# Third layer's attention: exponentials taken by ScalarE straight from PSUM, one per head, without VectorE's shift of the scores

## Chip, cores and metric

The kernel runs on one core of a Trainium2 chip. The metric is the time of one execution on the device in microseconds (us); lower is better. The engines are TensorE (PE; PEld are its weight loads), VectorE (DVE), ScalarE (ACT), GpSimd (POOL) and SyncE (SP).

## What is computed

Four transformer layers run one after the other on x, 8 batches of 256 rows of 256 numbers, with a context of 8 x 64 x 256. The change touches the last of them, which the code calls the third (they are counted from 0, and the names end in 3). It has two cross-attentions, one after the other, and an MLP:

```python
def _cross_attention(q_in, kv_in, wq, bq, wk, bk, wv, bv, wo, bo, bias_k, bias_v):
    qh = (q_in @ wq + bq).reshape(b, q_len, H, K)
    kh = (kv_in @ wk + bk).reshape(b, t, H, K)
    vh = (kv_in @ wv + bv).reshape(b, t, H, K)
    kh = jnp.concatenate([kh, jnp.broadcast_to(bias_k, (b, 1, H, K))], axis=1)
    vh = jnp.concatenate([vh, jnp.broadcast_to(bias_v, (b, 1, H, K))], axis=1)
    scale = jnp.sqrt(jnp.asarray(K, q_in.dtype))
    logits = jnp.einsum('bqhk,bthk->bhqt', qh, kh) / scale
    weights = jax.nn.softmax(logits, axis=-1)
    ctx = jnp.einsum('bhqt,bthk->bqhk', weights, vh).reshape(b, q_len, H * K)
    return ctx @ wo + bo
```

with H = 16 heads of K = 128 and t = 64 keys, to which one bias key per head is added; its input is a layer norm of x, and its output is added to x. Everything is float32.

## The kernel before, in words

For each attention the kernel first folds the heads' weights and the context into two tables (`heads_of`): g3 holds, for each batch, the keys already multiplied by the query weights, v3 the values already multiplied by the output weights, both with the bias key subtracted. So the score of the bias key is 0 for every row, and its exponential is that of minus the row's maximum.

Then `attend(a)` runs over 16 tiles of 128 rows, two for each batch; tile k of batch i is written (i, k), and k may run on past 1 into the following batches. The work on one tile:

- VectorE takes the layer norm's statistics (`stats`) and, after GpSimd's root (`root3`), normalises the rows (`normed`).
- TensorE turns the rows (`turn_normed`), ScalarE copies them to SBUF (`normed`), and TensorE makes the scores of all 16 heads, 128 x 1024, in two PSUM banks (`scores`). Two pairs of banks alternate.
- VectorE (`shifted`, lines 1908 to 1917) takes each head's maximum over its 64 keys with the sign turned (L1913), takes its minimum with 0 because of the bias key and puts it into column 64 of the head's row in p3 (L1915), and adds it to the scores, from PSUM into p3 (L1916).
- ScalarE (`weights`, line 1511) takes the exponential of the whole of p3 in place, 128 x 16 x 65 = 128x1040, with the scale as a constant (L1513; recorded as L1203, the helper `exp`).
- VectorE sums each head's 65 columns and inverts (`inverse`, L1923 and L1924). GpSimd multiplies the weights (`weights`, L2199).
- TensorE turns the weights in two halves (`turn`, L1148), ScalarE copies each half (`copied`, recorded as L1200, tile pT), and TensorE multiplies them with v3 (`rows_out`, L1157). VectorE adds the residual (`residual`, L1929).

Each engine runs its own program in order, and semaphores carry the hand-overs. On all engines the step of tile k in `batch` makes tile k+2's scores, exponential and sum beside the products of tile k. VectorE's order in a step is `stats(k+4)`, `shifted(k+2)`, `normed(k+4)`, `inverse(k+2)`, `residual(k)`; ScalarE's is `copied(k)`, `normed(k+3)`, `weights(k+2)`; TensorE's is `scores(k+2)`, `turn(k)`, `turn_normed(k+3)`, `rows_out(k)`. Before the first step, VectorE runs `shifted` and `inverse` of tile 0 and then of tile 1, ScalarE the exponentials of both.

In the second attention (a = 1) the list `feed` adds work of the following MLP to the last eight steps: on VectorE the layer norm of four tiles (`mlp_normed`, tiles stm, mvm, hnm) and the splitting of weights (tiles wa_low, xp_high, wb), on ScalarE copies of the turned rows (tile xc, ahead of `weights(k+2)`) and of weights (tile wa_high, behind it), on GpSimd roots and splits, on TensorE one turn a step.

The lines of ScalarE's work and of VectorE's before the change:

```python
def weights(i, k):                                   # ScalarE
    wait(D3t["shifted"], i, k)
    exp(p3[k % 2][:, :, :], p3[k % 2][:, :, :], scale=SCALE3).then_inc(A3["weights"].sem, 1)

def inverse(i, k):                                   # VectorE
    t = k % 2
    wait(A3["weights"], i, k)
    wait(G3["weights"], i, k - 2)
    own3("sum", i, k, v.tensor_reduce(sm3[t][:, :], p3[t][:, :, :], X, ALU.add))
    v.reciprocal(sm3[t][:, :], sm3[t][:, :]).then_inc(D3t["inverse"].sem, 1)
```

Of the kernel before, what the change touches and what calls it, by code (L numbers as in the profile page):

```python
# [35 lines left out]
P = 128  # L36
# [111 lines left out]
def build(nc, io, out):  # L148
    ctx = ExitStack()
    with ctx:  # L150
# [244 lines left out]
        E3 = tallies("attn_pe", own_pe, normed=2, scores=2, turned_a=2, turned_b=2, out=2)  # L395
        D3t = tallies("attn_dve", own_dve, stats=2, mean=2, eps=2, normed=2, max=2, floor=2, shifted=2, sum=2, inverse=2, rows=2)
        A3 = tallies("attn_act", own_act, normed=2, weights=2, copied_a=2, copied_b=2)
# [223 lines left out]
        def _(pe):  # L621
# [488 lines left out]
            def attend(a):  # L1110
# [19 lines left out]
                def scores(i, k):  # L1130
                    t, b = k % 2, i + k // 2
                    wait(A3["normed"], i, k)
                    wait(D3t["shifted"], i, k - 2)
                    for c in range(2):
                        for kt in range(KT):
                            last = mm(ps[:, 2 * t + c, :], hT[t][:, kt, :], g3[:, kt, bass.ds(b, 1), c * 512:(c + 1) * 512],  # L1136
                                      start=kt == 0, stop=kt == KT - 1)
                    last.then_inc(E3["scores"].sem, 1)
# [48 lines left out]
            for a in range(2):  # L1187
# [5 lines left out]
                attend(a)  # L1193
            pe.wait_ge(D3t["shifted"].sem, attn_end(D3t["shifted"], 1))
            mlp_products(1, m3)

        @block.scalar
        def _(act):
# [303 lines left out]
            def attend(a):  # L1502
# [7 lines left out]

                def weights(i, k):
                    wait(D3t["shifted"], i, k)
                    exp(p3[k % 2][:, :, :], p3[k % 2][:, :, :], scale=SCALE3).then_inc(A3["weights"].sem, 1)  # L1513

# [42 lines left out]
        def _(dve):  # L1557
# [324 lines left out]
            def attend(a):  # L1882
# [25 lines left out]
                def shifted(i, k):  # L1908

                    t = k % 2  # L1910
                    wait(E3["scores"], i, k)
                    sc = ps[:, 2 * t:2 * t + 2, :].rearrange("p c (h k) -> p (c h) k", k=SC)
                    own3("max", i, k, v.tensor_reduce(mx3[t][:, :], sc, X, ALU.max, negate=True))  # L1913
                    wait(G3["weights"], i, k - 2)
                    own3("floor", i, k, v.tensor_scalar(p3[t][:, :, SC], mx3[t][:, :], 0.0, None, ALU.min))  # L1915
                    v.tensor_tensor(p3[t][:, :, 0:SC], sc, p3[t][:, :, SC:SC + 1].broadcast_to([P, H3, SC]), ALU.add  # L1916
                                    ).then_inc(D3t["shifted"].sem, 1)

# [412 lines left out]
```

## Time and profile before

| what | value |
|---|---|
| median of 3 runs | 1161.15 us (1156.08 to 1161.51) |
| profiled execution | 1152.22 us, span 1150.4 us |
| TensorE busy | 1050.4 us, 91% of the span |
| VectorE busy | 738.7 us, 64% |
| ScalarE busy | 597.7 us, 52% |
| GpSimd busy | 444.1 us, 39% |

The span runs from the first to the last instruction of the profiled execution. In the trace, times are microseconds from the start of the span; "mean ns of one" is a single instruction's duration. A pair of brackets after an instruction gives the idle time of its engine before it and what ended it. Instructions that overlap their neighbours on the same engine are each counted whole. The first attention of the third layer takes about 664 to 802 us, the second about 900 to 1046 us. In the chain of waits, "issue" is time in which an engine waited for nothing that the profile shows.

### The profile page before, as it was taken

To read this page: it belongs to the slowest core of one execution; us is meant where nothing else is said; L and a number is where in the kernel's file an instruction comes from. 1 tells how busy PE (TensorE), PEld (TensorE's weight loads), DVE (VectorE), ACT (ScalarE), POOL (GpSimd) and SP (SyncE) were. 2 spreads that over 40 slices of the span, in tenths; PEclk is the share of its full clock that TensorE was granted. 3 is DMA by queue.
4 is the path that set the end of the run, shared out by engine and by line. 5 is a ranking of instruction groups with operands and counts; after the bars stand their busy time and mean duration, and the time that the engine had idled before them with its cause. 6 is when DMAs were issued, how large, how long until landed. Compare 5 with 4: busy or idle time off the path is not lost.

```text
span 1150.4 us, 18495 instructions
## 1 busy us (share of the span) xinstructions
PE 1050.4 (91%) x6532; PEld 765.4 (67%) x6532; DVE 738.7 (64%) x1494; ACT 597.7 (52%) x1101; POOL 444.1 (39%) x432
## 2 busy tenths in 40 slices
PE   5998977799999869999999989998999899989998
PEld 3776755456665536777678856666888567657777
DVE  5787743567677644356488876663888766774453
ACT  1687763266665644456378732322688333335443
POOL 3778866344331013113044433333444243334331
PEclk9999989899999999999999999999899999999999
DMA  8100006877765110100022300000221100000000
GB/s 298 29 1 2 1 3 117 123 101 106 106 109 64 64 49 1 65 1 19 12 82 93 102 1 1 1 1 1 91 94 56 73 1 1 1 1 1 19 28 28
DMA packets 37153, 55.95 MB, mean 49 GB/s; under 512 B 12551, under 2 KB 29511, under 8 KB 34759
## 3 DMA queue, kind: packets, MB, share of 16 engines
q1 hardware_dynamic: 34854, 53.99, 21.0%
q8 instruction: 53, 0.87, 0.3%
q10 hardware_dynamic: 2208, 0.79, 0.3%
q14 instruction: 38, 0.30, 0.1%
HBM read 45.34 MB, written 9.18 MB: 47 GB/s over the span
## 4 chain that ended last, share of the span: by engine, by line
PE 67%; DVE 9%; POOL 9%; issue 5%; ACT 5%; SPq 2%; DMA 2%; POOLq 0%; ACTq 0%; DVEq 0%
PE ps L1157 9%; PE ps L1041 7%; PE ps L1136 7%; PE ps L1008 5%; PE ps L938 5%; PE ps L833 4%; PE ps L1052 4%; PE ps L1062 4%; POOL p L2027 3%; PE ps L737 3%; PE ps L800 3%; PE ps L1009 2%; PE ps L814 2%; ACT pT L1200 2%; PE ps L852 1%
## 5 line engine op out<-in xcount | busy, mean ns | idle before, releaser
L1200 ACT ACTIVATE pT<-ps 128x512 f32<-128x512 f32 (+1 forms) x144 | 73.8, 557 | 160.0 <-PE ps L1148 123.6
L1681 DVE TENSOR_REDUCE nm<-ps 128x1 f32<-128x320 f32 x256 | 114.3, 485 | 53.4 <-PE ps L800 50.8
L1157 PE MATMUL ps<-v,pT 128*128 128x256 f32 x512 | 122.6, 392 | 10.7 <-ACT pT L1200 4.7
L2154 POOL TENSOR_TENSOR wl<-bun_m,wh 128x512 fp32r<-128x512 f32 x64 | 80.0, 1252 | 116.6 <-ACT wh L1200 116.6
L2199 POOL TENSOR_TENSOR pn<-p,sm 128x1024 f32<-128x1024 f32 x32 | 60.8, 1901 | 154.9 <-DVE sm L1924 154.9
L1157 PEld LDWEIGHTS ps<-v,pT 128*128 128x128 f32 x512 | 96.4, 194 | 30.5 <-ACT pT L1200 14.5
L1136 PE MATMUL ps<-g,hT 128*128 128x512 f32 x256 | 115.2, 593 | 1.2 <-DVE p L1916 1.2
L1203 ACT ACTIVATE p<-p 128x1024 f32<-128x1024 f32 (+1 forms) x64 | 68.4, 1069 | 63.7 <-DVE p L1916 55.4
L1008 PE MATMUL ps<-wb,hid_high 128*128 128x512 f32 x256 | 96.6, 416 | 0.0
L1203 ACT ACTIVATE pT<-ps 128x512 f32<-128x512 f32 x160 | 85.3, 607 | 15.5 <-PE ps L814 15.3
L800 PE MATMUL ps<-ks,qs 97*128 97x320 bf16 x256 | 71.2, 310 | 15.1 <-DVE nm L1681 7.9
L1136 PEld LDWEIGHTS ps<-g,hT 128*128 128x128 f32 x256 | 48.3, 190 | 50.1 <-issue 48.7
L1009 PE MATMUL ps<-wb,hid_low 128*128 128x256 f32 x256 | 71.7, 280 | 0.0
L1790 DVE TENSOR_TENSOR hid_low<-hidf,hid_high 128x512 fp32r<-128x512 f32 x64 | 49.0, 773 | 35.3 <-ACT hid_high L1200 35.1
L1416 ACT ACTIVATE hidf<-ps,vec 128x512 f32<-128x512 f32 x64 | 44.0, 688 | 52.0 <-PE ps L938 44.7
L2027 POOL TENSOR_TENSOR p<-p,mx 128x1024 f32<-128x1024 f32 x32 | 60.9, 1904 | 8.9 <-DVE mx L1628 8.9
L1913 DVE TENSOR_REDUCE mx<-ps 128x16 f32<-128x1024 f32 x32 | 38.9, 1217 | 35.4 <-PE ps L1136 35.4
L2174 POOL TENSOR_TENSOR xbm<-xr,row 128x256 f32<-128x256 f32 x32 | 24.4, 764 | 94.9 <-DVE xr L1808 94.2
L1923 DVE TENSOR_REDUCE sm<-p 128x16 f32<-128x1040 f32 x32 | 39.5, 1235 | 28.9 <-ACT p L1203 28.9
L1008 PEld LDWEIGHTS ps<-wb,hid_high 128*128 128x128 f32 x256 | 48.1, 188 | 13.9 <-issue 4.1
L800 PEld LDWEIGHTS ps<-ks,qs 97*128 97x128 bf16 x256 | 23.2, 97 | 48.6 <-DVE nm L1681 25.1
L833 PE MATMUL ps<-pT,vt 128*32 128x256 f32 x768 | 48.1, 383 | 2.2 <-ACT oT L1200 2.2
(225 smaller groups left out, 2608.9 us busy)
## 6 DMA issues: line engine op xcount, KB each, us to landing
bun_m<-in_heads SPq DMA_DIRECT2D x32, 515.0 KB, 3.5
ks<-k_parts SPq DMA_DIRECT2D x48, 160.0 KB
qs<-q_parts SPq DMA_DIRECT2D x48, 128.0 KB
q_parts<-qp SPq DMA_DIRECT2D x8, 384.0 KB, 9.2
k_parts<-kp SPq DMA_DIRECT2D x8, 384.0 KB, 7.6
w<-in_w SPq DMA_DIRECT2D x2, 1024.0 KB, 7.0
xr<-in_x SPq DMA_DIRECT2D x1, 2048.0 KB, 20.7
out<-xr SPq DMA_DIRECT2D x16, 128.0 KB, 1.7
```

Source lines behind the costliest of these rows:

```text
L800: mm(ps[:, u % 2, 0:KEYS1], qs1[i % 3][0:MASK_ROW + 1, h, t * P:(t + 1) * P], ks1[i % 3][0:MASK_ROW + 1, h, :], start=True, stop=True).the ...
L833: last = mm(ps[32 * j:32 * j + 32, 5, 0:S], vt1[i % 2][:, c, h, :], p, start=c == 0, stop=c == 2)
L1008: mm(ps[:, 2 + t, :], high, w["wb"][:, f, :, :].rearrange("p c d -> p (c d)"), start=f == 0, stop=False)
L1009: last = mm(ps[:, 2 + t, 0:D], low, w["wb"][:, f, 0, :], start=False, stop=f == FT - 1)
L1041: last = mm(ps[:, bank, :], head_weights(m, a)["w" + name[0]][:, kt, :], cp3[b][:, kt, :], start=n == 0 and kt == 0, stop=n == len(PARTS) ...
L1136: last = mm(ps[:, 2 * t + c, :], hT[t][:, kt, :], g3[:, kt, bass.ds(b, 1), c * 512:(c + 1) * 512], start=kt == 0, stop=kt == KT - 1)
L1157: last = mm(o, pT3[half][:, n, :], v3[:, bass.ds(i, 1), 4 * half + n, :], start=half == 0 and n == 0, stop=half == 1 and n == 3)
L1200: return nc.scalar.activation(o, x, ACT.Identity, bias=bias, scale=scale)
L1203: return nc.scalar.activation(o, x, ACT.Exp, bias=bias, scale=scale)
L1681: v.tensor_reduce(nm1[i % 2][:, t, h:h + 1], ps[:, u % 2, 0:KEYS1], X, ALU.max, negate=True).then_inc(D1t["maxima"].sem, 1)
L2027: g.tensor_tensor(p, p, mx0[u][:, :].unsqueeze(2).broadcast_to([P, H0 // 2, SC]), ALU.subtract).then_inc(G0s["shifted"].sem, 1)
L2154: g.tensor_tensor(wl3[m % 2][:, cols], bun[m % BUNS][:, cols], wh3[m % 2][:, cols].bitcast(F32), ALU.subtract).then_inc(GH["low"].sem, 1)
```

## The change

VectorE no longer adds the shift. After the maximum it makes one small instruction that takes the minimum with 0 and multiplies by the scale, in place in mx3. ScalarE reads the scores from PSUM head by head: 16 exponentials of 128x64, each with its head's column of mx3 as bias, and one of 128x16 for the bias key's column of p3. The waits move with the readers: TensorE may write a pair of banks again when ScalarE's exponentials of two tiles earlier are done (before: when VectorE's shift was done), ScalarE waits for GpSimd to have read p3 two tiles earlier (before: VectorE waited for it), and VectorE's maximum waits for the exponentials of two tiles earlier, which read the same mx3.

```diff
                 def scores(i, k):
                     t, b = k % 2, i + k // 2
                     wait(A3["normed"], i, k)
-                    wait(D3t["shifted"], i, k - 2)
+                    wait(A3["weights"], i, k - 2)
...
-            pe.wait_ge(D3t["shifted"].sem, attn_end(D3t["shifted"], 1))
+            pe.wait_ge(A3["weights"].sem, attn_end(A3["weights"], 1))
             mlp_products(1, m3)
...
                 def weights(i, k):
+                    t = k % 2
                     wait(D3t["shifted"], i, k)
-                    exp(p3[k % 2][:, :, :], p3[k % 2][:, :, :], scale=SCALE3).then_inc(A3["weights"].sem, 1)
+                    wait(G3["weights"], i, k - 2)
+                    for h in range(H3):
+                        exp(p3[t][:, h, 0:SC], ps[:, 2 * t + h // 8, h % 8 * SC:(h % 8 + 1) * SC], mx3[t][:, h:h + 1], SCALE3)
+                    exp(p3[t][:, :, SC], mx3[t][:, :]).then_inc(A3["weights"].sem, 1)
...
                     sc = ps[:, 2 * t:2 * t + 2, :].rearrange("p c (h k) -> p (c h) k", k=SC)
+                    wait(A3["weights"], i, k - 2)
                     own3("max", i, k, v.tensor_reduce(mx3[t][:, :], sc, X, ALU.max, negate=True))
-                    wait(G3["weights"], i, k - 2)
-                    own3("floor", i, k, v.tensor_scalar(p3[t][:, :, SC], mx3[t][:, :], 0.0, None, ALU.min))
-                    v.tensor_tensor(p3[t][:, :, 0:SC], sc, p3[t][:, :, SC:SC + 1].broadcast_to([P, H3, SC]), ALU.add
-                                    ).then_inc(D3t["shifted"].sem, 1)
+                    v.tensor_scalar(mx3[t][:, :], mx3[t][:, :], 0.0, SCALE3, ALU.min, ALU.mult).then_inc(D3t["shifted"].sem, 1)
```

ScalarE's program at the start of an attention, from the copy of the third tile's turned rows on (tile hT; pT are the copies of turned weights), before:

```order
L1200 ACTIVATE hT_0<-ps 128x256
L1203 ACTIVATE p3_0<-p3_0 128x1040
L1203 ACTIVATE p3_1<-p3_1 128x1040
L1200 ACTIVATE pT3_0<-ps 128x512
L1200 ACTIVATE pT3_1<-ps 128x512
```

and with the change:

```order
L1200 ACTIVATE hT_0<-ps 128x256
L1203 ACTIVATE p3_0<-ps,mx3_0 128x64 x16
L1203 ACTIVATE p3_0<-mx3_0 128x16
L1203 ACTIVATE p3_1<-ps,mx3_1 128x64 x16
L1203 ACTIVATE p3_1<-mx3_1 128x16
L1200 ACTIVATE pT3_0<-ps 128x512
L1200 ACTIVATE pT3_1<-ps 128x512
```

The copies of turned weights stand behind 34 instructions in place of two.

VectorE's program in a step with MLP work, late in the second attention (tiles p, mx and sm are p3, mx3 and sm3 with the buffer's number; stm, mvm, hnm, wa_low are the MLP's), before:

```order
L1742 TENSOR_SCALAR hnm<-xr,mvm 128x256
L1772 TENSOR_TENSOR wa_low<-bun_m,wa_high 128x2x256
L1896 BN_STATS st<-xr 128x6
L1898 BN_AGGR mv_0<-st 128x2
L1899 TENSOR_SCALAR mv_0<-mv_0 128x1
L1913 TENSOR_REDUCE mx_0<-ps 128x16
L1915 TENSOR_SCALAR p_0<-mx_0 128x16
L1916 TENSOR_TENSOR p_0<-ps,p_0 128x16x64
L1905 TENSOR_SCALAR hn<-xr,mv_0 128x255
L1923 TENSOR_REDUCE sm_0<-p_0 128x16
L1924 RECIPROCAL sm_0<-sm_0 128x16
L1929 TENSOR_TENSOR xr<-ps,xb_0 128x256
```

and with the change (line numbers are those of the changed kernel):

```order
L1746 TENSOR_SCALAR hnm<-xr,mvm 128x256
L1776 TENSOR_TENSOR wa_low<-bun_m,wa_high 128x2x256
L1900 BN_STATS st<-xr 128x6
L1902 BN_AGGR mv_0<-st 128x2
L1903 TENSOR_SCALAR mv_0<-mv_0 128x1
L1918 TENSOR_REDUCE mx_0<-ps 128x16
L1919 TENSOR_SCALAR mx_0<-mx_0 128x16
L1909 TENSOR_SCALAR hn<-xr,mv_0 128x255
L1925 TENSOR_REDUCE sm_0<-p_0 128x16
L1926 RECIPROCAL sm_0<-sm_0 128x16
L1931 TENSOR_TENSOR xr<-ps,xb_0 128x256
```

The addition from PSUM is gone; the sum, which waits for ScalarE, and all behind it keep their order.

## Rows read from the trace of the kernel before

**Rows 1.** The page's chain that ended last, by engine, whole span.

```profile
PE 67%; DVE 9%; POOL 9%; issue 5%; ACT 5%; SPq 2%; DMA 2%; POOLq 0%; ACTq 0%; DVEq 0%
```

**Rows 2.** Timeline of VectorE, first attention's middle: start us, us, instruction, idle before.

```profile
703.82 1.23 DVE L1913 TENSOR_REDUCE mx<-ps 128x16 f32<-128x1024 f32 x1 [1.90 <-PE ps L1136]
705.08 0.18 DVE L1915 TENSOR_SCALAR p<-mx 128x16 f32<-128x16 f32 x1
705.29 1.23 DVE L1916 TENSOR_TENSOR p<-ps,p 128x1024 f32<-128x1024 f32 x1
...
707.65 1.24 DVE L1923 TENSOR_REDUCE sm<-p 128x16 f32<-128x1040 f32 x1 [0.81 <-ACT p L1203]
...
712.16 1.23 DVE L1913 TENSOR_REDUCE mx<-ps 128x16 f32<-128x1024 f32 x1 [1.90 <-PE ps L1136]
```

**Rows 3.** Timeline of ScalarE, the same stretch.

```profile
704.32 1.08 ACT L1200 ACTIVATE pT<-ps 128x512 f32<-128x512 f32 x2 [5.03 <-PE ps L1148]
705.28 0.39 ACT L1200 ACTIVATE hT<-ps 128x256 f32<-128x256 f32 x1
706.55 1.07 ACT L1203 ACTIVATE p<-p 128x1040 f32<-128x1040 f32 x1 [0.88 <-DVE p L1916]
```

**Rows 4.** The chain in order of time, start of the first attention: start us, us, what.

```profile
669.68 1.23 DVE mx L1913
...
673.51 1.25 DVE sm L1923
...
674.95 1.17 DVE mx L1913
...
676.14 0.92 DVE p L1915
...
678.34 0.02 ACT p L1203
...
679.32 0.59 ACT pT L1200
```

**Rows 5.** The chain in order of time, end of the second attention.

```profile
993.05 0.43 ACT xc L1200
...
993.75 1.08 ACT p L1203
...
1031.73 1.08 ACT p L1203
...
1034.27 0.37 DVE xr L1929
```

**Rows 6.** Timeline of TensorE, starts of the first attention and end of the second.

```profile
672.52 3.67 PE L1136 MATMUL ps<-g,hT 128*128 128x512 f32 x8 [0.59 <-DVE p L1916]
...
679.95 3.72 PE L1157 MATMUL ps<-v,pT 128*128 128x256 f32 x16 [1.57 <-ACT pT L1200]
...
1034.78 6.59 PE L1157 MATMUL ps<-v,pT 128*128 128x256 f32 x16 [3.61 <-DVE xr L1929]
```

**Rows 7.** ScalarE's groups by shape: count, then busy us, mean ns of one, idle.

```profile
L1203 ACT ACTIVATE p<-p 128x1040 f32<-128x1040 f32 x32 | 34.2, 1070 | 55.4 <-DVE p L1916 55.4
L1203 ACT ACTIVATE p<-ps,sm 128x64 f32<-128x64 f32 x16 | 4.9, 307 | 0.9 <-DVE sm L1759 0.7
```

**Rows 8.** Timeline of ScalarE in two earlier layers: instructions with a bias pointer.

```profile
166.44 0.62 ACT L1200 ACTIVATE aoT<-ps,vec 128x128 f32<-128x128 f32 x2 [3.91 <-PE ps L722]
166.96 0.38 ACT L1200 ACTIVATE oT<-ps 128x256 f32<-128x256 f32 x1
...
570.78 0.32 ACT L1203 ACTIVATE p<-ps,sm 128x64 f32<-128x64 f32 x1
570.98 0.64 ACT L1200 ACTIVATE wh<-bun_m 128x514 fp32r<-128x514 f32 x1
```

**Rows 9.** Windows: stretch, its us, busy (count) of PE, PEld, DVE, ACT, POOL; PEclk, DMA, GB/s.

```profile
195.00:196.00 1.00, 0.00 (x0) 0.00 (x0) 1.00 (x3) 0.00 (x0) 0.72 (x3) 1.00 0.96 267
...
1034.00:1035.00 1.00, 0.22 (x1) 0.25 (x2) 0.96 (x4) 0.00 (x0) 0.57 (x1) 0.50 0.00 0
```

More of the change, by code:

```diff
@@ L395, in build @@
         E3 = tallies("attn_pe", own_pe, normed=2, scores=2, turned_a=2, turned_b=2, out=2)
-        D3t = tallies("attn_dve", own_dve, stats=2, mean=2, eps=2, normed=2, max=2, floor=2, shifted=2, sum=2, inverse=2, rows=2)
+        D3t = tallies("attn_dve", own_dve, stats=2, mean=2, eps=2, normed=2, max=2, shifted=2, sum=2, inverse=2, rows=2)
         A3 = tallies("attn_act", own_act, normed=2, weights=2, copied_a=2, copied_b=2)
```

## The prediction

> **What bounds the kernel now.** I read the chain that ended last first: 67% of the span lies on TensorE and 9% on VectorE [rows 1]. So a change to ScalarE and VectorE counts only where TensorE waits for them, and I went through the two attentions of the third layer piece by piece.
>
> In the **middle** of an attention TensorE sets the pace. The row maxima of neighbouring tiles start at 703.82 and 712.16 us, 8.34 us apart, and before each one VectorE stood idle for 1.90 us until the scores came [rows 2]. ScalarE's exponential there starts at 706.55 us; the next thing that ScalarE owes TensorE is the copy of turned weights, one period after that of 704.32 us [rows 3].
>
> There are two other places. At the **start** of each attention no earlier tile is there to work on. The chain runs from the maximum of tile 0 (669.68 us) through its exponential and its sum, then the maximum, the floor and the exponential of tile 1, and only then to the copy of turned weights that lets TensorE go on (679.32 us), because that copy stands behind both exponentials in ScalarE's program: 9.64 us in all [rows 4]. The second attention begins with the same chain. At the **end of the second** attention VectorE also carries work for the last MLP. There the chain leaves TensorE at 993.05 us and stays on ScalarE, VectorE and GpSimd until 1034.27 us [rows 5]; TensorE, which had run ahead, then stood still for 3.61 us [rows 6]. On this stretch lie five exponentials, the first at 993.75 us and the last at 1031.73 us [rows 5].
>
> **What is removed.** Each tile loses VectorE's addition of the shift. It starts at 705.29 us and ScalarE starts at 706.55, so 1.26 us leaves the way from maximum to exponential [rows 2, 3]. It also loses one exponential of 128x1040, 1.07 us [rows 7].
>
> **What is added.** The floor, 128x16 on VectorE, now also multiplies and writes another tile; its shape stays, so I keep its price. ScalarE gets 17 instructions a tile in place of one: 16 of 128x64 from PSUM with a pointer as bias, and one of 128x16. The trace has that very form, alone: 307 ns [rows 7]. In a sequence neighbours overlap, so the price is the distance between starts. The one exponential of this form that is followed at once began at 570.78 us and its successor at 570.98, 0.20 us later. Two 128x128 copies with a bias pointer from 166.44 us were followed at 166.96, 0.26 us each for twice the columns [rows 8]. A column costs about (1070 - 307) / (1040 - 64) = 0.78 ns [rows 7], so 64 columns fewer bring that to 0.21 us. I take 0.20 us, from the row nearest in form, for all 17: **E = 3.4 us** a tile, 2.33 more than now.
>
> The bounds: of the plain copies, two of 128x512 take 0.96 us up to the next start [rows 3], 0.48 each; 448 columns fewer leave 0.13 us, so E is at least 2.2. With no overlap at all it is 17 x 0.307 = 5.2.
>
> The Trainium skill, "ScalarE: Activation LUTs", section "What ACT_TABLE_LOAD costs", says that an instruction with a bias pointer takes 280 ns and 0.833 ns a column, and that neighbours overlap by 93 ns. For 64 columns that is an estimated 0.24 us, 4.1 us for 17, and the sum below would be +17 us by it instead of +10.9. The row at 570.78 us speaks for the shorter distance.
>
> **The middle.** VectorE now waits for ScalarE inside its own order: sum, reciprocal, the residual rows and the next tile's statistics are queued behind that wait. From the maximum to the end of the floor pass 1.44 us, plus 0.03 for the hand-over; from the start of the sum (707.65 us) until VectorE is free for the next maximum (712.16 less 1.90 idle) 2.61 us [rows 2]. VectorE's round is then 1.5 + E + 2.6, or 7.5 us against TensorE's 8.34, and 7.9 where ScalarE's copy, busy until 705.67 us [rows 3], holds the exponential back. That is still hidden. The cover is gone from E = 4.2 on; each tile would then pay the difference. TensorE's new wait (scores of a tile behind the exponential of two tiles earlier) and ScalarE's new wait on GpSimd's weights of two tiles earlier are both met more than half a period ahead, so what is queued behind them does not move. ScalarE's copies for the next tile stand behind the 17 instructions, but 1.4 us of copies [rows 3] and 3.4 us fit into a period, also with the MLP's copies beside them.
>
> **The start.** Maximum and floor with hand-over 1.48 us, E with hand-over 3.43, sum to the next maximum 1.44 (674.95 - 673.51), maximum and the slow floor 2.14 (0.92 of it the floor, while GpSimd works beside it), E again less 0.09 of overlap with the copy: 11.8 us against 9.64 [rows 4]. That is 2 x (2.33 - 1.26) = **+2.1 us**, and there are two starts: +4.3. TensorE issues the third tile's scores about 2 us later there, and is through with them about when GpSimd's first weights come.
>
> **The end of the second attention.** At 993.75 us it is not the shift that ends ScalarE's wait but its own MLP copy of 993.05 us [rows 5], so this tile pays the whole 2.33 and gets nothing back. The other four pay 2.33 and save 1.26: 2.33 + 4 x 1.07 = **+6.6 us**. Nothing swallows it, since TensorE already waits for VectorE at 1034.78 us [rows 6]; what was late by 3.61 us is late by more, and some tiles before it will show short waits too.
>
> **Sum.** Nine exponentials on the chain at +2.33 and eight shifts at -1.26 make +10.9 us. The profiled execution took 1152.22 us, 1.8 more than its span, so it would take 1163.1. It lies 8.9 us below the median of the three runs; I keep that offset: 1161.15 + 10.9 = **1172 us**, 0.9% slower. What a measurement of this kernel can tell from no change is about 0.5%, 5.8 us.
>
> **The rivals.**
> - *Small instructions cost more.* If the pointer's set-up sets the distance whatever the columns are, 0.24 to 0.26 us as in the pair at 166.44 us [rows 8], E is 4.1 to 4.4. The nine then pay 27 to 30 us and get back 10.1: +17 to +20. At 4.4 VectorE's round of 8.5 us is also above TensorE's, by 0.16 in some 21 tiles (13 in the first attention, 8 in the second before the MLP's work begins): +3. That gives 1178 to 1184. The page's figure above is this case. For it: 307 ns alone is six times the columns' share. Against it: the 0.20 at 570.78 us. At the bound of 5.2 the nine cost +27 and the middle 21 x 0.96 more: about 1208.
> - *Not slower: ScalarE streams.* If instructions of one function and one tile follow each other like the plain copies, E is 2.2, and nine times 1.13 more is paid for by eight shifts: +0.1 us, 1161. The turning point is a distance of 0.13 us; a gain beyond 0.5% needs one under 0.09. For it: the next pointer could be fetched during the instruction ahead. Against it: both rows with a pointer show 0.20 and more [rows 8].
> - *TensorE's clock in the starts.* TensorE ended its second scores at 671.93 us and stood for 0.59, later for 1.57 [rows 6]. Now the third scores would wait until 669.68 + 1.48 + 3.43 = 674.6 us, 2.7 us of standing, and some 2.5 follow before the first product with the values. After 3.61 us of standing it ran at 0.50, the 1.2 GHz level, and 16 matmuls took 6.59 us where 3.72 are usual [rows 6, 9]. If that happens in both starts, up to 2.9 us each come on top: up to 1178. Against it: in 195 to 196 us, a microsecond without any matmul, the clock still shows 1.00 [rows 9].
> - *No change that can be told.* If E is 2.8 or less, or if part of the delay at the end runs beside waits on GpSimd that I count in the chain, under 5.8 us is left: 1162 to 1166.
>
> **How the numbers follow.** The forecast as worked out, E between 2.9 and 3.9, has 0.58; dearer instructions 0.14; the clock in the starts 0.08; no change that can be told 0.12; ScalarE that streams 0.08, half of it a gain beyond 0.5%. So slower 0.80, same 0.16, faster 0.04. The range takes in E from 2.5 to 4.2 and the clock, 1163 to 1183; the far bounds of 2.2 and 5.2 are the 2 in 10 left out.
>
> **What would show it.** ScalarE's exponentials stand 0.20 us apart, 512 instructions more in all, and VectorE's busy time falls by 39 us. In the middle, maximum to sum takes some 5.3 us in place of 3.83, the period stays at 8.34 and the idle time before the maximum shrinks to about 0.5. In the start the copy comes 11.8 us after the first maximum in place of 9.64, and at the end the residual row of 1034.27 us comes 6.6 us later beyond the starts' shift. The forecast is wrong if the distance is not near 0.20 us, if the period grows, or if a span without TensorE's waits moves.

## The result, and the profile after

| | before | after |
|---|---|---|
| median of 4 runs each, side by side | 1158.62 us (1154.37 to 1161.51) | 1172.37 us (1168.61 to 1175.21) |
| ratio, 95% interval | | 1.012 [1.0068, 1.0171] |
| profiled execution, span | 1152.22 us, 1150.4 us | 1175.21 us, 1173.4 us |
| TensorE busy | 1050.4 us | 1064.5 us |
| VectorE busy | 738.7 us | 704.5 us |
| ScalarE busy | 597.7 us | 674.7 us |

The change makes the kernel 13.75 us slower. The two profiled executions lie 23.0 us apart, so before anything else one has to ask how much of that belongs to the change. I took the first maximum of the third layer's first attention as a mark, since no instruction ahead of it differs. It comes at 669.68 us before [rows 4] and at 677.79 after; over all fourteen profiles of this study, whose kernels do the same up to that point, it lies anywhere from 669.68 to 679.26. The windows of the changed kernel between 60 and 240 us (60 to 120, 120 to 180 and 180 to 240) show a lower granted clock than those of before (0.93, 0.93 and 0.83 against 1.00, 0.94 and 0.89). So 8.1 us of the 23.0 are a spread of the earlier layers. **The third layer itself took 15.0 us more.** Everything below is measured from that first maximum, so that this spread drops out.

In this table a maximum is the start of VectorE's L1918 (L1913 before), and the end of the second attention is the MLP's first product on TensorE (L938):

| us | before | after | difference |
|---|---|---|---|
| first attention, 1st to 15th maximum | 109.18 | 113.20 | +4.0 |
| 15th maximum to 1st of the second attention | 126.64 | 127.39 | +0.75 |
| second attention, 1st to 9th maximum | 59.14 | 62.37 | +3.2 |
| 9th maximum to the MLP's first product | 81.28 | 88.28 | +7.0 |
| first maximum to the MLP's first product | 376.24 | 391.24 | +15.0 |

The marks before (the first of them, 669.68, stands in [rows 4]), then after (the last of them, 1069.03, stands with the ends below):

```profile
778.86 1.22 DVE L1913 TENSOR_REDUCE mx<-ps 128x16 f32<-128x1024 f32 x1 [2.70 <-PE ps L1136]
905.50 1.22 DVE L1913 TENSOR_REDUCE mx<-ps 128x16 f32<-128x1024 f32 x1
964.64 1.23 DVE L1913 TENSOR_REDUCE mx<-ps 128x16 f32<-128x1024 f32 x1 [1.89 <-PE ps L1136]
1045.92 0.81 PE L938 MATMUL ps<-xp_high,wa_high 128*128 128x512 f32 x2
...
677.79 1.22 DVE L1918 TENSOR_REDUCE mx<-ps 128x16 f32<-128x1024 f32 x1
790.99 1.23 DVE L1918 TENSOR_REDUCE mx<-ps 128x16 f32<-128x1024 f32 x1 [1.24 <-PE ps L1136]
918.38 1.22 DVE L1918 TENSOR_REDUCE mx<-ps 128x16 f32<-128x1024 f32 x1
980.75 1.23 DVE L1918 TENSOR_REDUCE mx<-ps 128x16 f32<-128x1024 f32 x1 [0.44 <-PE ps L1136]
```

ScalarE's groups by shape, after (count, then busy us, mean ns of one, idle), answer to [rows 7]:

```profile
L1203 ACT ACTIVATE p<-ps,mx 128x64 f32<-128x64 f32 x512 | 108.7, 376 | 30.9 <-DVE mx L1919 30.9
L1203 ACT ACTIVATE p<-mx 128x16 f32<-128x16 f32 x32 | 11.5, 360 | 0.0
```

Busy time counts overlapping instructions once (not each whole, as said ahead of the prediction): 512 x 376 ns would be 192.5 us, and the row has 108.7. So the 376 ns is not what one of them costs. For that one reads the distance between starts. The middle of the first attention on ScalarE, after (the tile of the second maximum in [rows 2]; start us, us, instruction, idle before):

```profile
724.79 1.08 ACT L1200 ACTIVATE pT<-ps 128x512 f32<-128x512 f32 x2 [3.58 <-PE ps L1148]
725.76 0.39 ACT L1200 ACTIVATE hT<-ps 128x256 f32<-128x256 f32 x1
726.02 3.40 ACT L1203 ACTIVATE p<-ps,mx 128x64 f32<-128x64 f32 x16
729.17 0.38 ACT L1203 ACTIVATE p<-mx 128x16 f32<-128x16 f32 x1
```

Sixteen distances lie between 726.02 and 729.17, 0.197 us each; the first attention's first tile gives 0.1975 (679.25 to 682.41). The same tile on VectorE, after, answers to [rows 2]:

```profile
724.29 1.23 DVE L1918 TENSOR_REDUCE mx<-ps 128x16 f32<-128x1024 f32 x1 [0.44 <-PE ps L1136]
725.55 0.17 DVE L1919 TENSOR_SCALAR mx<-mx 128x16 f32<-128x16 f32 x1
...
729.58 1.24 DVE L1925 TENSOR_REDUCE sm<-p 128x16 f32<-128x1040 f32 x1 [3.18 <-ACT p L1203]
...
732.63 1.23 DVE L1918 TENSOR_REDUCE mx<-ps 128x16 f32<-128x1024 f32 x1 [0.41 <-PE ps L1136]
```

From maximum to sum 5.29 us in place of 3.83, and 0.44 us of idle time before the maximum in place of 1.90, with the scores still what ends it. The period of the tiles stays 8.34 us (724.29 to 732.63): most of VectorE's slack has been spent, TensorE lost nothing here.

**The starts.** TensorE at the start of the first attention, then of the second, after; they answer to the first two rows of [rows 6]:

```profile
682.90 3.67 PE L1136 MATMUL ps<-g,hT 128*128 128x512 f32 x8 [2.87 <-ACT p L1203]
686.41 1.04 PE L1148 MATMUL ps<-cst,pn 128*128 128x128 f32 x8
...
690.40 5.41 PE L1157 MATMUL ps<-v,pT 128*128 128x256 f32 x16 [2.73 <-ACT pT L1200]
695.64 3.60 PE L1136 MATMUL ps<-g,hT 128*128 128x512 f32 x8
...
700.42 3.72 PE L1157 MATMUL ps<-v,pT 128*128 128x256 f32 x16
...
923.49 5.37 PE L1136 MATMUL ps<-g,hT 128*128 128x512 f32 x8 [2.87 <-ACT p L1203]
...
930.98 3.72 PE L1157 MATMUL ps<-v,pT 128*128 128x256 f32 x16 [1.03 <-ACT pT L1200]
...
940.23 3.69 PE L1157 MATMUL ps<-v,pT 128*128 128x256 f32 x16 [1.00 <-DVE xr L1931]
```

In both, the first product with the values starts 12.6 us after the first maximum (690.40 - 677.79, 930.98 - 918.38), where it started 10.27 us after it before, 679.95 less 669.68 [rows 4, 6]: +2.3 us. What is added to that differs. In the first start the product itself takes 5.41 us for 3.72. In the second the *scores* take the longer time, 5.37 us, which runs inside the wait for ScalarE's copy and costs nothing, but the second product then stands 1.00 us for the residual of tile 0. That residual (L1931) stands in VectorE's program behind the sum of tile 2, and that sum behind tile 2's exponentials. The granted clock, in windows of the changed kernel (stretch, its us, busy and count of PE, PEld, DVE, ACT, POOL; PEclk, DMA, GB/s):

```profile
682.90:686.40 3.50, 3.50 (x8) 1.46 (x9) 3.36 (x4) 0.04 (x1) 1.90 (x1) 1.00 0.02 5
690.40:695.60 5.20, 5.20 (x16) 4.30 (x17) 3.93 (x8) 2.15 (x10) 3.08 (x3) 0.67 0.00 0
690.40:691.40 1.00, 1.00 (x5) 0.90 (x6) 0.96 (x3) 0.71 (x2) 0.00 (x0) 1.00 0.00 0
692.40:693.40 1.00, 1.00 (x4) 0.74 (x3) 0.96 (x2) 0.00 (x0) 1.00 (x2) 0.50 0.00 0
923.49:928.70 5.21, 5.21 (x9) 2.15 (x9) 3.36 (x4) 1.75 (x9) 1.90 (x1) 0.67 0.00 0
930.98:934.50 3.52, 3.52 (x16) 3.13 (x17) 3.31 (x7) 0.71 (x2) 2.41 (x2) 1.00 0.00 0
```

Two stretches are granted 0.67, a mean over parts at the 1.2 and parts at the 2.4 GHz level: in the first attention after two waits of 2.87 and 2.73 us with 4.8 us of work between them, in the second after the one wait of 2.87. In the first, the granted clock was still 1.00 in the first microsecond of the product and only then fell to 0.50. The kernel before shows a fall as well, soon after the microsecond of [rows 9]: TensorE had stood 2.73 us there, until 196.67, and then it worked at 0.50:

```profile
198.00:199.00 1.00, 0.81 (x3) 0.21 (x2) 0.89 (x2) 0.00 (x0) 0.86 (x2) 0.50 0.83 244
```

**The ends.** TensorE at the end of the first attention, then of the second, after:

```profile
806.30 3.69 PE L1157 MATMUL ps<-v,pT 128*128 128x256 f32 x16 [1.23 <-DVE xr L1931]
...
1026.55 1.96 PE L1157 MATMUL ps<-v,pT 128*128 128x256 f32 x8 [1.53 <-DVE xr L1931]
...
1037.74 1.97 PE L1157 MATMUL ps<-v,pT 128*128 128x256 f32 x8 [1.52 <-DVE xr L1931]
...
1058.06 6.42 PE L1157 MATMUL ps<-v,pT 128*128 128x256 f32 x16 [5.38 <-DVE xr L1931]
...
1069.03 0.81 PE L938 MATMUL ps<-xp_high,wa_high 128*128 128x512 f32 x2
```

Behind each of these waits is VectorE's residual. At 1058.06 us TensorE stood 5.38 us where it was 3.61 [rows 6]; the other waits, earlier in the stretch, are of the same kind (before, the one such wait there was 0.34 us). From one maximum to the next it takes 10.88, 11.29, 11.19, 10.39 and 9.91 us there (before 9.42, 10.30, 10.00, 9.20 and 8.73).

### The profile page after: what moved, and what is told of

Same layout as the page of the kernel before. It is cut to its first block, busy times and chain, and to the rows that moved or that the text cites. A ratio compares the mean times of both kernels' runs of the same rounds, so it can differ in the third digit from the quotient of the medians.

```text
span 1173.4 us, 19006 instructions
## 1 busy us (share of the span) xinstructions
PE 1064.5 (91%) x6532; PEld 773.5 (66%) x6532; DVE 704.5 (60%) x1462; ACT 674.7 (57%) x1613; POOL 444.1 (38%) x432
## 4 chain that ended last, share of the span: by engine, by line
PE 66%; DVE 9%; POOL 9%; ACT 8%; issue 6%; DMA 2%; SPq 1%; POOLq 0%; ACTq 0%; DVEq 0%
PE ps L1157 8%; PE ps L1041 7%; PE ps L1136 6%; PE ps L1008 5%; PE ps L938 5%; PE ps L833 4%; ACT p L1203 4%; PE ps L1052 4%; PE ps L1062 4%; PE ps L737 3%; POOL p L2029 3%; PE ps L800 3%; PE ps L1009 2%; PE ps L814 2%; ACT pT L1200 2%
## 5 line engine op out<-in xcount | busy, mean ns | idle before, releaser
L1203 ACT ACTIVATE p<-ps,mx 128x64 f32<-128x64 f32 x512 | 108.7, 376 | 30.9 <-DVE mx L1919 30.9
L1995 POOL TENSOR_TENSOR mv<-mv,cst 128x1 f32<-128x1 f32 x48 | 26.3, 549 | 60.2 <-DVE mv L1642 35.3
```

What stands on the lines that cost most here:

```text
L1203: return nc.scalar.activation(o, x, ACT.Exp, bias=bias, scale=scale)
```

## The experiments

Eleven of the twelve kernels are variants of the changed one, and before_mlp_work_moved is one of the kernel before. All were profiled, so the stages can be read in each. The second column is the ratio of the medians of runs made side by side, with its 95% interval; where a kernel ran once, its time stands there with the median of the kernel before, and no ratio. In the stage columns here "1st" is first to 15th maximum, "end" 9th maximum of the second attention to the MLP's first product, "all" the first maximum to that product.

| kernel | time beside before | 1st | end | all |
|---|---|---|---|---|
| before | | 109.18 | 81.28 | 376.24 |
| after | 1.012 [1.0068, 1.0171] | 113.20 | 88.28 | 391.24 |
| starts_by_vector | 1.0061 [1.0027, 1.0096] | 110.03 | 87.93 | 385.73 |
| end_by_vector | 1.0056 [1.0026, 1.0086] | 112.36 | 82.47 | 384.79 |
| middle_by_scalar | 1.0014 [0.9982, 1.0045] | 110.05 | 81.68 | 379.31 |
| three_more_in_the_middle | 1166.45 us, before 1156.65, one run | 113.59 | 87.94 | 390.41 |
| eight_more_in_the_middle | 1183.61 us, before 1157.9, one run | 123.55 | 87.22 | 399.96 |
| changed_mlp_work_in_the_wait | 1.0044 [1.002, 1.0067] | 112.39 | 77.36 | 379.90 |
| changed_wait_filled_starts_by_vector | 0.9968 [0.9946, 0.9991] | 109.18 | 77.35 | 373.48 |
| before_mlp_work_moved | 0.9965 [0.9943, 0.9987] | 109.18 | 75.01 | 371.65 |
| no_pointer | 1153.1 us, before 1157.14, one run | 108.64 | 81.23 | 374.58 |
| two_heads_each | 1159.89 us, before 1157.14, one run | 109.08 | 81.24 | 376.02 |
| one_shift_a_row | 0.9919 [0.989, 0.9948] | 106.96 | 77.57 | 368.40 |
| one_shift_a_row_mlp_work_moved | 0.9905 [0.9867, 0.9942] | 106.96 | 74.04 | 365.11 |

### Where it is lost: the old path for some tiles

The first three give some tiles the old path back: floor into p3, the shift on VectorE, one exponential. They share this edit (cut to its main lines, ScalarE's first, then VectorE's) and differ in one condition.

```diff
+        def by_vector(a, i, k):
+            n = 2 * i + k
+            return n < 2
...
+                    if by_vector(a, i, k):
+                        exp(p3[t][:, :, :], p3[t][:, :, :], scale=SCALE3).then_inc(A3["weights"].sem, 1)
+                        return
...
                     own3("max", i, k, v.tensor_reduce(mx3[t][:, :], sc, X, ALU.max, negate=True))
+                    if by_vector(a, i, k):
+                        wait(G3["weights"], i, k - 2)
+                        floors.append(k)
+                        v.tensor_scalar(p3[t][:, :, SC], mx3[t][:, :], 0.0, None, ALU.min).then_inc(D3t["floor"].sem, 1)
+                        dve.wait_ge(D3t["floor"].sem, D3t["floor"].seed + len(floors))
+                        v.tensor_tensor(p3[t][:, :, 0:SC], sc, p3[t][:, :, SC:SC + 1].broadcast_to([P, H3, SC]), ALU.add
+                                        ).then_inc(D3t["shifted"].sem, 1)
+                        return
```

**starts_by_vector** (`n < 2`: tiles 0 and 1 of each attention).

> Tiles 0 and 1 of both attentions take the shift by VectorE and one exponential again, as before; all other tiles as changed. My theory (the loss is the exponentials that lie on the chain in the two starts and at the end of the second attention): from the first maximum of the first attention to the first product of the last MLP were 376.2 us before and 391.2 after; the starts hold 4.0 and 3.2 us of these 15.0, so this kernel takes 384 us there, and about 7 us less than the change in all. Rival (the 17 instructions cost something in every tile, for example by reading PSUM beside the other engines): only 4 of 32 tiles are undone, so 389 us or more.

The third layer took 385.73 us, 5.5 less than the changed kernel's; 384 were expected, and 389 or more by the rival. TensorE at the first start (lines of this kernel are shifted):

```profile
682.58 3.72 PE L1162 MATMUL ps<-v,pT 128*128 128x256 f32 x16 [1.56 <-ACT pT L1205]
...
691.80 3.69 PE L1162 MATMUL ps<-v,pT 128*128 128x256 f32 x16 [0.98 <-DVE xr L1947]
```

The first product comes 10.27 us after the first maximum (672.31), as before, and at the full clock. The second product's wait for the residual stays, 0.98 us: it hangs on the third exponential, which this kernel leaves to ScalarE. So a start costs 2.3 us through two exponentials and 0.9 through the third.

**end_by_vector** (`a == 1 and n >= 11`: the last five tiles of the second attention).

> Tiles 11 to 15 of the second attention take the shift by VectorE and one exponential again; all other tiles as changed. My theory: 7.2 of the 15.0 us lie there, so from the first maximum to the MLP's first product 384 us. Rival (a cost in every tile): 5 of 32 tiles undone, 389 us.

The end fell from 88.28 to 82.47 us, 384.79 in all (384 expected, 389 by the rival). What stays of it, 1.2 us, begins one tile earlier: from the maximum of tile 10 to that of tile 11 it still takes 10.87 us, against 9.42 before. In this kernel's first start the clock did not fall, and it shows what the third exponential then costs:

```profile
683.41 3.72 PE L1162 MATMUL ps<-v,pT 128*128 128x256 f32 x16 [2.72 <-ACT pT L1205]
...
692.65 3.69 PE L1162 MATMUL ps<-v,pT 128*128 128x256 f32 x16 [0.99 <-DVE xr L1947]
```

Its start still cost 3.2 us (112.36 - 109.18). With the slow product of the changed kernel the second product no longer waits, so the two do not add: a start pays 2.3 us and the larger of 1.0 (third exponential) and 1.7 (clock).

**middle_by_scalar** (both conditions: 23 tiles remain with the changed path).

> Tiles 0 and 1 of both attentions and tiles 11 to 15 of the second are as before, the 23 tiles between as changed. My theory: the 17 exponentials are hidden there, the stretch takes 376 to 377 us and the whole is within 0.5% of the kernel before. Rival (a cost in every tile): 23 of 32 tiles still pay, 386 us, 0.9% slower than before.

1.0014 [0.9982, 1.0045]: no difference that can be told from before. That was expected, but the trace has 379.31 us and not 376 to 377 (386 by the rival). 3.1 us remain: 0.9 for the third exponential in each start, 0.9 at the end of the first attention, 0.4 at the end of the second. The last is a net figure: the tile ahead of the five still costs 1.5 us (10.88 for 9.42 to the next maximum), and 1.2 come back because the slow product there took 5.38 us where it was 6.59 [rows 6]. So the middle is free, as predicted, up to the tile ahead of the end.

### How far the middle's cover reaches

Both kernels add exponentials of 128x64 into a spare tile, for tiles 4 to 13 of the first attention:

```diff
+                    for h in range(8) if a == 0 and 4 <= 2 * i + k < 14 else ():
+                        exp(spare[:, h, :], ps[:, 2 * t + h // 8, h % 8 * SC:(h % 8 + 1) * SC], mx3[t][:, h:h + 1], SCALE3)
```

**three_more_in_the_middle** (3 in place of 8).

> As the kernel with eight further exponentials, but three: E is 4.1 us in tiles 4 to 13 of the first attention. That kernel's maxima came 9.42 us apart, so VectorE's round is 4.3 plus E. My theory: 4.3 + 4.1 = 8.4 us, at the edge of TensorE's 8.34, so the maxima come 8.3 to 8.45 us apart and from the first to the fifteenth maximum it takes 113.2 to 114.5 us as against 113.2 with the change and 123.6 with eight more. Rival (every exponential more costs time): 3/8 of the way, 117 us.

The maxima of these tiles lie 8.39 to 8.44 us apart, and the first to the fifteenth take 113.59 us: both as expected, and far from the rival's 117.

**eight_more_in_the_middle**

> In tiles 4 to 13 of the first attention ScalarE makes 8 further exponentials of 128x64 into a spare tile, which nothing reads. E grows from 3.5 to 5.1 us. My theory: VectorE's round, 4.1 us plus E, is then 9.2 us against TensorE's 8.34, so the maxima of these tiles come 9.2 us apart and the first attention grows by some 8 us. Rival (ScalarE works beside VectorE, and the pace stays TensorE's): 8.34 us apart.

VectorE, then TensorE, in the middle of that attention:

```profile
735.72 1.22 DVE L1921 TENSOR_REDUCE mx<-ps 128x16 f32<-128x1024 f32 x1
736.98 0.39 DVE L1922 TENSOR_SCALAR mx<-mx 128x16 f32<-128x16 f32 x1
...
742.58 1.24 DVE L1928 TENSOR_REDUCE sm<-p 128x16 f32<-128x1040 f32 x1 [4.28 <-ACT p L1204]
...
745.11 1.23 DVE L1921 TENSOR_REDUCE mx<-ps 128x16 f32<-128x1024 f32 x1
```

```profile
744.53 3.69 PE L1158 MATMUL ps<-v,pT 128*128 128x256 f32 x16 [1.21 <-DVE xr L1934]
```

VectorE's idle time before the maximum is gone and its round of 9.4 us is the period; the first attention grew by 10.35 us, where some 8 were expected. The round was expected at 9.2; the other 0.2 is the floor, which takes 0.39 us in place of 0.17: it ended at 737.37, when GpSimd's instruction beside it did (xb, 736.62 to 737.35). With three more the round, with some 4.1 us of exponentials, has just passed TensorE's 8.34. Taken back from the 9.4 at 5.1 us of exponentials, the cover ends at some 4.05; the prediction had said 4.2.

### Is the end a queue? The MLP's work moved into the wait

On VectorE the work of `feed` moves from behind `residual(k)` to ahead of `inverse(k+2)`, that is into the wait for ScalarE; GpSimd's `mlp_root` moves ahead of `weights(k+2)`, because VectorE's `mlp_normed` needs it.

```diff
-                        if k + 2 < left:
-                            inverse(i, k + 2)
-                        residual(i, k)
                         for move, t in feed(a, i, k):
                             if move == "N":
                                 mlp_normed(0, t)
...
+                        if k + 2 < left:
+                            inverse(i, k + 2)
+                        residual(i, k)
```

**changed_mlp_work_in_the_wait**

> The changed kernel, with VectorE's MLP work in the second attention moved from behind the residual rows into the wait for ScalarE's exponentials, and GpSimd's root for it ahead of its weights. My theory: VectorE's round at the end, 11.2 us, loses the 3 to 3.6 us of that work and falls under TensorE's 8.56, so TensorE no longer stands still at the end: from the ninth maximum of the second attention to the MLP's first product 74 us instead of 88.3, and the whole returns to about the kernel before (ratio 0.998 to 1.003). Rival (the end is bound by ScalarE, or the work is late for the MLP): 82 us or more.

```profile
1034.55 3.72 PE L1157 MATMUL ps<-v,pT 128*128 128x256 f32 x16 [0.31 <-ACT pT L1200]
1041.54 3.69 PE L1157 MATMUL ps<-v,pT 128*128 128x256 f32 x16 [2.40 <-DVE xr L1931]
1048.17 3.69 PE L1157 MATMUL ps<-v,pT 128*128 128x256 f32 x16 [2.06 <-DVE xr L1931]
```

These are TensorE's last three products. The end fell by 10.9 us to 77.36, not to 74: TensorE still waits twice for the residual. The first time it stands behind the last sum, which had waited 3.25 us for ScalarE (1039.59). The second time, at 1047.59 us, the residual had itself waited 4.22 us for GpSimd's row (xb), which stands behind GpSimd's other MLP work. The product at the half clock is gone (3.69 for 6.42 us). The whole was 1.0044 of before, just above the 0.998 to 1.003 expected.

**changed_wait_filled_starts_by_vector** (this move, and the old path for tiles 0 to 3 of each attention) and **before_mlp_work_moved** (this move in the kernel before):

> As changed_mlp_work_in_the_wait, and tiles 0 to 3 of both attentions take the shift by VectorE and one exponential as before. My theory: the starts return too, from the first maximum to the MLP's first product 369 us against 376.2 before, so 0.5 to 0.7% faster than before. Rival: the gain of the filled wait is lost again in the MLP, no change.

> The kernel before, with the same move of the MLP's work and of GpSimd's root, nothing else. VectorE waits there for 1.1 us only, but GpSimd's root is no longer behind its weights (1.4 us of waiting). My theory: the round of 10 us loses these 2 to 2.5 us and comes to about 8 us, under or near TensorE's 8.56, so 370 to 372 us to the MLP's first product, 0.3 to 0.5% faster than before: what the move gives does not need the change. Rival (only the long wait for ScalarE makes room): 375 us.

Both are faster than before, by 0.32% [0.09, 0.54] and 0.35% [0.13, 0.57]. The second expectation was met, the first missed by 4.5 us (373.48 for 369): it counted on an end of 74 us, which took 77.35, and 1.2 us more went between the attentions (127.80 for 126.64). The gain is the move's and owes nothing to the change. The move has two parts, VectorE's work and GpSimd's root, and no run parts them. With four tiles on the old path the first start is exactly that of before (109.18), so tiles 2 and 3 hold the rest; that it is tile 2's exponential follows from the wait in starts_by_vector.

### What an exponential with a pointer costs

**no_pointer** and **two_heads_each** change only the 16 exponentials. Neither computes the attention: the first leaves the maximum out of the exponentials, the second shifts two heads by the maximum of one. They ran once each and serve for prices alone:

```diff
-                    for h in range(H3):
-                        exp(p3[t][:, h, 0:SC], ps[:, 2 * t + h // 8, h % 8 * SC:(h % 8 + 1) * SC], mx3[t][:, h:h + 1], SCALE3)
+                    for h in range(H3):
+                        exp(p3[t][:, h, 0:SC], ps[:, 2 * t + h // 8, h % 8 * SC:(h % 8 + 1) * SC], scale=SCALE3)
```

```diff
+                    for h in range(0, H3, 2):
+                        exp(p3[t][:, h:h + 2, 0:SC], ps[:, 2 * t + h // 8, h % 8 * SC:(h % 8 + 2) * SC], mx3[t][:, h:h + 1], SCALE3)
```

> Only a question of price: the 16 exponentials of a tile keep their shape and place, but take a constant in place of the head's column as bias (the maximum is left out of them; the maximum, its floor and the sum are still made). If the pointer is what sets the distance of 0.20 us, they stand nearer together, down to the 0.13 us that the plain copies bound: E about 2.2 us, max to sum 4.1 us in place of 5.3, and the starts and the end lose about 17 x 0.07 = 1.2 us for each of nine tiles. Rival: the distance belongs to the instruction whatever its bias is: 0.20 us, and nothing changes.

> The price of columns: 8 exponentials of 128x128 with a pointer in place of 16 of 128x64 (the second head of each pair takes the first one's maximum, so these weights are other numbers). A fixed part and 0.78 ns a column give 0.1975 + 64 x 0.00078 = 0.25 us from one to the next, E about 2.2 us. Rival: the pointer sets the distance and columns up to 128 ride along: 0.20 us, E about 1.8 us. In the first case the starts come nearly back to what they were with VectorE's shift, and the end of the second attention as well.

ScalarE in the middle of the first attention, no_pointer:

```profile
707.53 2.00 ACT L1203 ACTIVATE p<-ps 128x64 f32<-128x64 f32 x16
709.19 0.45 ACT L1203 ACTIVATE p<-mx 128x16 f32<-128x16 f32 x1
```

and two_heads_each:

```profile
704.88 2.19 ACT L1203 ACTIVATE p<-ps,mx 128x128 f32<-128x128 f32 x8
706.88 0.31 ACT L1203 ACTIVATE p<-mx 128x16 f32<-128x16 f32 x1
```

Without a pointer the distance is (709.19 - 707.53) / 16 = 0.104 us, with one and twice the columns (706.88 - 704.88) / 8 = 0.25. So the pointer costs 0.1975 - 0.104 = 0.094 us an instruction and 64 columns cost 0.25 - 0.1975 = 0.053. The rival that the pointer alone sets the distance falls: columns are paid on top. The 0.104 also lies under the 0.13 us that the prediction had taken from the plain copies as the least. Both kernels bring the third layer back to about before's 376.24 us (374.58 and 376.02), since their exponentials take 16 x 0.104 + 0.45 = 2.1 and 8 x 0.25 + 0.31 = 2.3 us in all: that is the turning point of 2.2 which the prediction's second rival had named.

### A version that beats both

A softmax may be shifted by any number that the entries of a head share, so one maximum a row serves all 16 heads. Then one exponential with one pointer is enough, and VectorE's shift stays dropped. This holds in exact numbers. In float32 a head whose scores all lie far below the row's maximum would lose its exponentials to zero, and no run here tries such inputs.

```diff
-                    for h in range(H3):
-                        exp(p3[t][:, h, 0:SC], ps[:, 2 * t + h // 8, h % 8 * SC:(h % 8 + 1) * SC], mx3[t][:, h:h + 1], SCALE3)
+                    exp(p3[t][:, :, 0:SC], ps[:, 2 * t:2 * t + 2, :].rearrange("p c (h k) -> p (c h) k", k=SC), mx3[t][:, 0:1], SCALE3)
...
-                    sc = ps[:, 2 * t:2 * t + 2, :].rearrange("p c (h k) -> p (c h) k", k=SC)
+                    sc = ps[:, 2 * t:2 * t + 2, :].rearrange("p c n -> p (c n)")
...
-                    own3("max", i, k, v.tensor_reduce(mx3[t][:, :], sc, X, ALU.max, negate=True))
-                    v.tensor_scalar(mx3[t][:, :], mx3[t][:, :], 0.0, SCALE3, ALU.min, ALU.mult).then_inc(D3t["shifted"].sem, 1)
+                    own3("max", i, k, v.tensor_reduce(mr3[t][:, :], sc, X, ALU.max, negate=True))
+                    v.tensor_scalar(mx3[t][:, :], mr3[t][:, 0:1].broadcast_to([P, H3]), 0.0, SCALE3, ALU.min, ALU.mult).then_inc(D3t["shifted"].sem, 1)
```

> A softmax may be shifted by any number that all entries of a head share, so one maximum a row, over all 16 heads, does for every head. VectorE takes it over the 1024 scores and spreads its floor over 16 columns; ScalarE then needs one exponential of 128x1024 from PSUM with one pointer, and the one of 128x16. VectorE's shift stays dropped. If what the change costs is the number of instructions with a pointer (0.0975 us for the pointer, 0.05 for 64 columns, some 0.05 fixed), E is about 1.5 us, maximum to sum 3.0 us against 3.83 before and 5.3 with the change. Two starts and the end then give back what the change cost and 8 x 0.8 us more: first maximum to MLP 368 to 371 us against 376.24 before and 391.24 changed; 0.4 to 0.7% faster than before. Rival: what the change costs lies in reading PSUM from ScalarE while TensorE writes other banks there, or in the waits that it moved: then this kernel stays above 380 us.

> The same with the MLP's work moved as in changed_mlp_work_in_the_wait. If the end of the second attention is then bound by TensorE, as it was in before_mlp_work_moved (8.56 us from one maximum to the next), only the starts' gain of some 2 us each comes on top of that kernel's 371.65: 367 to 369 us, 0.6 to 0.9% faster than before. Rival: the gain of the end is had twice (no TensorE bound): under 364 us.

VectorE in the middle of the first attention, one_shift_a_row, against the rows of after above:

```profile
701.79 1.22 DVE L1918 TENSOR_REDUCE mr<-ps 128x1 f32<-128x1024 f32 x1 [2.20 <-PE ps L1137]
703.04 0.17 DVE L1919 TENSOR_SCALAR mx<-mr 128x16 f32<-128x16 f32 x1
...
704.79 1.24 DVE L1925 TENSOR_REDUCE sm<-p 128x16 f32<-128x1040 f32 x1 [1.25 <-ACT p L1204]
```

Maximum to sum takes 3.00 us, as expected (3.83 before, 5.29 after), and the third layer 368.4 us, 7.8 less than before. The rival, that reading PSUM from ScalarE or the moved waits cost the time, falls: this kernel keeps both. It is 0.81% [0.52, 1.10] faster than before, a little more than the 0.4 to 0.7% expected. With the MLP's work moved as well it is 0.95% [0.58, 1.33] faster; the intervals overlap, and the traces show 365.11 against 368.4 us, between the two expectations: the end takes 74.04 us with 8.56 us from one maximum to the next, which is TensorE's pace there.

## Why the prediction was right, and which of its steps were not

The sign, the mechanism in the main (exponentials on the chain at the starts and the end, none in the middle) and the time came out: 1172.37 us for 1172, ratio 1.012 for 1172 / 1161.15 = 1.0093. The agreement in microseconds is luck: the kernel before, side by side, came out at 1158.62 us and not at 1161.15, and these 2.5 us make up for most of what the sum lacks. The sum was +10.9 us; the runs show 13.75 between the medians and the traces 15.0 in the third layer. Step by step:

- **The price E.** 0.20 us an instruction was taken, 0.1975 measured. But E is 16 x 0.1975 + 0.35 = 3.51 us, not 17 x 0.20 = 3.4: the last instruction of a tile has no successor to overlap with as far as VectorE's sum is concerned, so it counts with its whole 0.35. That is 0.11 us for each exponential on the chain. Each tile at the end pays 1.18 us (maximum to sum 5.00 and 5.04 for the last two) and not 1.07.
- **The rival of dearer instructions** did not come. The Trainium skill, "ScalarE: Activation LUTs", section "What ACT_TABLE_LOAD costs", makes it 0.24 us an instruction by estimate. The measured 0.1975 decides against that sum. The same section of the Trainium skill gives 93 ns for a pointer operand; the 0.094 us between the changed kernel and no_pointer agrees with that part. The Trainium skill, "Perfetto Trace Analysis", section "Optimizing Scalar/DVE Operations", gives ScalarE an overhead of about 93 ns on SBUF and 51 on PSUM, 42 less, which as an estimate turns 0.24 into 0.20; no run here has this form from SBUF in a row, so that part is not shown.
- **The middle** went as worked out: 5.3 us from maximum to sum (5.29), about 0.5 idle (0.44), the period 8.34, and middle_by_scalar shows it at no cost up to the tile ahead of the end. The cover's end at 4.2 came out at some 4.05 in the kernels with three and eight more.
- **The starts: two terms missing.** The copy of turned weights was to come 11.8 us after the first maximum and came at 11.84 (689.63 less 677.79). But a start cost 4.0 and 3.2 us, not 2.1. The step that failed is the count of exponentials on the chain: "the maximum, the floor and the exponential of tile 1, and only then" the copy. The chain does not end there. VectorE's residual of tile 0 stands behind tile 2's sum, and before the change that wait was still covered. It adds 1.0 us. And the rival of the clock came true in part: in the first start the slow product adds 1.7 us in place of the 1.0; in the second the clock fell inside a wait and cost nothing. The row that the prediction set against this rival stopped too soon: two microseconds later the clock stood at 0.50 (198 to 199 us, shown with the starts above).
- **The end of the first attention** was taken as free. The stretch to the second attention cost 0.75 us: the last tile has no scores beside its exponential to hide it, and the product of tile 14 waited 1.23 us for the residual queued behind the last sum, where it had waited 0.31 for ScalarE's copy.
- **The end of the second attention: right in size (7.0 for 6.6), with terms that were partly others.** The first tile of the chain was to pay 2.33 because ScalarE's own MLP copy held it back. It paid 0.99 (10.30 to 11.29), because the tile before it, which the prediction held to be covered, had already made VectorE 1.46 us later against that copy (9.42 to 10.88): the maximum now stood 0.85 us ahead of the copy in place of 2.31, so the copy held almost nothing back. Four times 1.18 follow, and the last product is 0.17 us shorter (6.42 for 6.59): 1.46 + 0.99 + 4.72 - 0.17 = 7.0.
- **VectorE's busy time** fell by 34.2 us, not 39. The additions are gone (39.2 us), but the floor takes 309 ns on average where it took 245, 2.1 us in all; the other 2.9 us are spread: no other group of instructions differs by more than 0.4. The floor is long beside GpSimd's wide instructions: in the first start it took 0.90 us and ended at 686.33, GpSimd's multiplication (684.40, 1.90 us) at 686.30.

So the true sum is 4.0 + 0.75 + 3.2 + 7.0 = 15.0, 4 us more than predicted. Set on the 1161.15 us of the runs shown that would be 1176, still inside the range of 1163 to 1183, which the clock and the dearer E had widened.

## What to carry to other kernels

Price a small ScalarE instruction by the distance to the next start, never by its duration, and count the last of a group whole; splitting one wide instruction into 17 bought nothing here, while a shared pointer (here one maximum for all heads) can keep it one. On an engine that runs in order, follow a longer wait to everything queued behind it in each stage apart: in the middle it was covered, while at the starts and the ends TensorE also waited for the residual behind it. And fill such a wait with independent work that stands behind it: moving the MLP's work there, with GpSimd's root for it, gained 0.35% even in the kernel before.

## What had not been expected of the hardware

- An instruction's recorded duration depends on its neighbours: the same exponential of 128x64 with a pointer is 307 ns alone [rows 7] and 376 ns in a sequence of 16, where it costs 0.1975 us of ScalarE's time.
- Reading the maximum over 1024 scores into one number took VectorE as long as into 16 (1.22 us for either): the size of the result did not show.
- The granted clock was 0.67 over the 5.2 us after a wait of 2.87 us in the second start, while in end_by_vector waits of 2.85 and 2.72 us in the first start left the product at its usual 3.72 us. Equal waits did not give equal clocks.
